# Router chain, base products and gate products of a latent-attention kernel moved among the steps of its first iteration

**Profiler page.** The page is one execution under the profiler, slowest core; times in us unless marked ns, Lnnn a source line. Parts: engine busy times, 40 slices in busy tenths (PEclk is TensorE's granted clock), DMA queues, the critical chain, the costliest instruction groups (busy, mean ns, idle before and its releaser), DMA issues. The chain is left out here.

```text
span 534.9 us, 10996 instructions
## 1 busy us (share of the span) xinstructions
PE 478.9 (90%) x3088; PEld 371.7 (69%) x3088; DVE 417.5 (78%) x1315; ACT 388.0 (73%) x1080; POOL 389.6 (73%) x336
## 2 busy tenths in 40 slices
PE   4889889997999898989999899989998899899877
PEld 3777667765776676757776777668766787677554
DVE  5787768568887887778788778888788878788876
ACT  3665267469778877788788778887888868888740
POOL 0456647546899988987787778776878588778892
PEclk9999969998999999999999999999999989999999
DMA  7641056635878677658876786778677897787663
GB/s 267 202 117 37 0 108 129 119 65 112 191 139 144 119 179 151 139 110 192 166 142 129 177 178 131 143 163 180 129 143 156 203 218 142 145 185 120 113 127 143
DMA packets 197794, 76.90 MB, mean 144 GB/s; under 512 B 172928, under 2 KB 189952, under 8 KB 197632
## 3 DMA queue, kind: packets, MB, share of 16 engines
q1 hardware_dynamic: 197328, 75.54, 66.3%
q10 hardware_dynamic: 432, 1.00, 0.5%
HBM read 24.60 MB, written 2.10 MB: 50 GB/s over the span
## 5 line engine op out<-in xcount | busy, mean ns | idle before, releaser
L689 ACT ACTIVATE probsHL<-bank,rinv 128x128 f16<-128x128 f32 (+3 forms) x256 | 134.9, 527 | 64.9 <-DVE rinv L1062 51.7
L1054 DVE SCALAR_TENSOR_TENSOR probsHL<-bank,rinv,probsHL 128x128 f16<-128x128 f32 (+3 forms) x256 | 139.6, 545 | 46.1 <-ACT probsHL L689 43.1
L1046 DVE CUSTOM_DVE_ANT_0 bank<-bank,mask 128x128 f32<-128x128 f32 (+3 forms) x256 | 125.6, 491 | 21.0 <-PE bank L504 20.8
L843 POOL TENSOR_TENSOR ql<-q,qh 128x512 fp32r<-128x512 f32 x64 | 82.4, 1288 | 74.0 <-ACT qh L672 74.0
L678 ACT ACTIVATE bank<-bank,nmax 128x128 f32<-128x128 f32 (+3 forms) x256 | 128.1, 500 | 7.1 <-DVE nmax L1046 6.6
L504 PE MATMUL bank<-kTh,qh 128*128 128x128 f32 (+3 forms) x256 | 98.7, 385 | 29.2 <-DVE probsHL L1054 27.7
L504 PEld LDWEIGHTS bank<-kTh,qh 128*128 128x128 f32 x256 | 48.6, 190 | 69.8 <-DVE probsHL L1054 49.6
L796 POOL TENSOR_TENSOR q<-q,CQ 64x512 f32<-64x512 f32 x60 | 77.0, 1283 | 23.4 <-DMA qs<-q 18.9
L504 PE MATMUL bank<-kTl,qh 128*128 128x128 f32 (+3 forms) x256 | 83.8, 327 | 0.0
L504 PE MATMUL bank<-kTh,ql 128*128 128x128 f32 (+3 forms) x256 | 83.7, 327 | 0.0
L799 POOL TENSOR_TENSOR q<-q,qs 64x512 f32<-64x512 f32 x60 | 76.6, 1277 | 4.7
(11 more groups left out here) (120 smaller groups left out, 887.0 us busy)
## 6 DMA issues: line engine op xcount, KB each, us to landing
Wbuf<-in_wp SPq DMA_DIRECT2D x64, 144.0 KB, 3.1
qs<-q SPq DMA_DIRECT2D x120, 64.0 KB, 2.4
Wbuf<-in_wp SPq DMA_DIRECT2D x64, 112.0 KB, 2.8
xin<-in_x SPq DMA_DIRECT2D x8, 256.0 KB, 4.8
probsT<-probsHL SPq DMA_TRANSPOSE x128, 3.9
xres<-in_x SPq DMA_DIRECT2D x8, 256.0 KB, 3.1
out<-acc SPq DMA_DIRECT2D x8, 256.0 KB, 2.0
Wbuf<-in_wb SPq DMA_DIRECT2D x1, 1024.0 KB, 9.6
```

The costliest lines, as they stand in the source:

```text
L689: act.activation(PN[n // 2 % 4][:, f:f + w], sBank[n % 4][:, 0:w], ACT.Identity, scale=rinv[:, n // 2 % 4, n % 2:n % 2 + 1]).then_inc(s_ph, 1)
L843: pool.tensor_tensor(ql[u % 4][:, :], q32[u % AHEAD][:, :], qh[u % 4][:, :].bitcast(f32), ALU.subtract)\
L1046: dve.tensor_tensor_reduce(sBank[n % 4][:, 0:w], sBank[n % 4][:, 0:w], mask[:, S - w:S], 1.0, -MASKED, ALU.add, ALU.min, nmax[:, n % 8:n % ...
L1054: dve.scalar_tensor_tensor(out=dst[:, f + w:f + 2 * w], in0=sBank[n % 4][:, 0:w], scalar=rinv[:, n // 2 % 4, n % 2:n % 2 + 1], in1=dst[:, ...
```

**Starting point.**

- median of three executions: 536.88 us (535.06 to 537.56)
- profiled execution: its own time / its span: 536.67 us / 534.9 us
- TensorE busy: 478.9 us (90%)
- VectorE busy: 417.5 us (78%)
- ScalarE busy: 388.0 us (73%)
- GpSimd busy: 389.6 us (73%)
- mean granted TensorE clock: 0.98

**Reference program.**

```python
xn = _layernorm(x)
# s: latent attention of xn
q = _rms_norm(xn @ wq_a.T, q_norm_w) @ wq_b.T           # 32 heads of 128 + 64 (rotated)
kv = xn @ wkv_a.T                                       # latent 64 + rotated key 64
kv_up = _rms_norm(kv_c, kv_norm_w) @ wkv_b.T            # k_nope, v of each head
probs = softmax(where(causal, (q_nope k_nope + q_pe k_pe) * scale, min))
s = (probs @ v) @ wo.T
# g: gate from a base product and the low-rank products of two of 8 experts
topk_p, topk_i = top_k(softmax(xn @ W_router.T), 2)
w = sum(one_hot(topk_i) * topk_p / sum(topk_p))
h = einsum('td,erd->ter', xn, lora_A)
g = silu(xn @ W_base.T + b_base + einsum('ter,eor,te->to', h, lora_B, w) * 2)
return x + s * g
```

**Change tried.** Base products of tiles 2 and 3 go from before step 0 to after steps 1 and 5, into the bank of the latent output, which the first product of probabilities with latents uses later. The third score comes right after the second. VectorE's router chain goes into steps 1 and 3, the exponential of it on ScalarE to step 2, the weighting on GpSimd to step 4. The fillers "ffn" become first and second halves of the base products (tiles 4 to 7, drained by one VectorE addition each) and low-rank products alone (tiles 0 to 3), spread over steps 2 to 29; the transposes of the weighted hidden values go from steps 4 and 5 to 9 and 10. ScalarE's tanh of the gate goes from steps 22 to 29 to steps 24 to 31, in another order of tiles. The zeroing of acc is dropped, and its first addition is a copy.

```diff
--- before.py
+++ after.py
@@ -83,10 +83,8 @@
         out.append(("A", pair + 2))
     if qt == 3 and UPI * it + s // 4 + AHEAD < NU:
         out.append(("q", UPI * it + s // 4 + AHEAD))
-    if s in (4, 5) and it == 0:
-        out.append(("HT", s - 4))
-    if s in FFN_STEPS and it == 0:
-        out.append(("ffn", FFN_STEPS.index(s)))
+    if it == 0:
+        out += GATE_STEPS.get(s, [])
     if s in OUT_STEPS and (it or s >= SPI - 2):
         out.append(("out", NT * (it if s >= SPI - 2 else it - 1) + OUT_STEPS.index(s)))
     if s in M_STEPS:
@@ -95,7 +93,9 @@
 
 
 AHEAD = 4
-FFN_STEPS = [8, 10, 12, 13, 14, 16, 18, 20]
+GATE_STEPS = {2: [("first", 4)], 4: [("first", 5)], 6: [("first", 6)], 9: [("HT", 0)], 10: [("HT", 1)], 13: [("second", 4)], 14: [("lora", 0)], 16: [("lora", 1)], 17: [("second", 5)], 18: [("first", 7)], 21: [("second", 6)], 22: [("second", 7)], 26: [("lora", 2)], 29: [("lora", 3)]}
+BASE_STEPS = [1, 5]
+TANH = [0, 1, 4, 5, 6, 7, 2, 3]
 OUT_STEPS = [30, 2, 5, 6, 10, 13, 16, 18]
 M_STEPS = [21, 25]
 PV_STEPS = [1, 4]
@@ -212,10 +212,12 @@
         s_T = [sem(f"probs_transposed{i}") for i in range(4)]
         s_rc, s_ri = sem("row_sums_inverted"), sem("row_scales_ready")
         s_PV, s_oh, s_o = sem("latent_out"), sem("latent_out_high"), sem("latent_out_split")
-        s_acc0 = sem("acc_zeroed")
         s_pm, s_fx, s_xr, s_out = (sem("sum_gated"), sem("residual_added"), sem("x_reloaded"), sem("stored"))
         s_lg = sem("last_product_gated")
         s_base, s_based = sem("base_psum"), sem("base_drained")
+
+        def base_bank(t):
+            return tBank[t] if t < 2 else oBank
 
         def unit_of(n):
             return n // NQ
@@ -346,7 +348,7 @@
                             load(p + 2, kind, j)
                 if n // SPI == RELOAD and n % 2 and n % SPI < 2 * NT:
                     t = n % SPI // 2
-                    sp.wait_ge(s_drained, DR["ffn", NT - 1])
+                    sp.wait_ge(s_th, NT)
                     sp.dma_start(xres[:, t, :], x_t[:, t, :]).then_inc(s_xr, 16)
             for t in range(NT):
                 sp.wait_ge(s_drained, DR["out", NT * (NI - 1) + t])
@@ -475,19 +477,33 @@
                     pe.wait_ge(s_wbl, KD)
                     pe.wait_ge(s_prc, NT)
                 if t >= 2:
-                    pe.wait_ge(s_based, t - 1)
-                base_products(tBank[t % 2], t, True).then_inc(s_base, 1)
-
-            def linear(it, t):
-
-                dst = ring_slot(it, ("ffn", t))
-                if t == 0:
-                    pe.wait_ge(s_drained, DR["HT", 1])
-                if t >= NB:
-                    base_products(dst, t, False)
-                pe.matmul(dst[:, :], hwT[:, t, :], lbT[:, :], start=(t < NB), stop=True).then_inc(s_full, 1)
-
-            fill = {"HT": lora_transposes, "ffn": linear, "A": absorb, "q": query, "M": merge, "out": out_project}
+                    pe.wait_ge(s_based, t)
+                base_products(base_bank(t), t, True).then_inc(s_base, 1)
+
+            def half_base(dst, t, half, last):
+                n, tok = 0, slice(t * P, (t + 1) * P)
+                for k in range(2 * half, 2 * half + 2):
+                    for a, b in three:
+                        mm = pe.matmul(dst[:, :], (xTh, xTl)[a][:, k, tok], (wbh, wbl)[b][:, k, :],
+                                       start=(n == 0), stop=(last and n == 5))
+                        n += 1
+                return mm
+
+            def first_half(it, t):
+                half_base(ring_slot(it, ("first", t)), t, 0, True).then_inc(s_full, 1)
+
+            def second_half(it, t):
+                dst = ring_slot(it, ("second", t))
+                half_base(dst, t, 1, False)
+                pe.wait_ge(s_drained, DR["HT", 1])
+                pe.matmul(dst[:, :], hwT[:, t, :], lbT[:, :], start=False, stop=True).then_inc(s_full, 1)
+
+            def lora(it, t):
+                dst = ring_slot(it, ("lora", t))
+                pe.wait_ge(s_drained, DR["HT", 1])
+                pe.matmul(dst[:, :], hwT[:, t, :], lbT[:, :], start=True, stop=True).then_inc(s_full, 1)
+
+            fill = {"HT": lora_transposes, "first": first_half, "second": second_half, "lora": lora, "A": absorb, "q": query, "M": merge, "out": out_project}
 
 
             def scores(it, n):
@@ -510,6 +526,8 @@
                 b = ob % B
                 for j in (half, half + 2):
                     pe.wait_ge(s_T[j], W(it, 16 * (ob + 1), 16 * OPI))
+                if ob == 0 and half == 0:
+                    pe.wait_ge(s_based, NB)
                 if ob >= 1 and half == 0:
                     pe.wait_ge(s_o, W(it, ob, OPI))
                 q0 = 2 * half
@@ -565,16 +583,17 @@
             key_query_transposes(6)
             key_query_transposes(7)
             scores(0, 1)
+            pe.wait_ge(s_based, 1)
+            scores(0, 2)
             base(1)
             pe.wait_ge(s_qkl, NT)
             query(0, 2)
             query(0, 3)
-            base(2)
-            base(3)
-            pe.wait_ge(s_based, NB)
-            scores(0, 2)
+            pe.wait_ge(s_based, 2)
             for s in range(SPI):
                 step(0, 0, s)
+                if s in BASE_STEPS:
+                    base(2 + BASE_STEPS.index(s))
             with pe.Fori(1, NI - 1) as i:
                 for s in range(SPI):
                     step(i, 1, s)
@@ -749,17 +768,18 @@
             exps(0, 0)
             exps(0, 1)
             high_query(0, 1)
-            act.wait_ge(s_ed, 1)
-            act.activation(eg[:, :], gap[:, :], ACT.Exp).then_inc(s_ex, 1)
             high_probs(0, 0)
             def gate_tanh(t):
-                act.wait_ge(s_drained, DR["ffn", NT - 1])
+                act.wait_ge(s_drained, max(DR["second", NT - 1], DR["lora" if t < NB else "second", t]))
                 act.activation(tanh[:, t, :], gate[:, t, :], ACT.Tanh, scale=0.5).then_inc(s_th, 1)
 
             for s in range(SPI):
                 step(0, 0, s)
-                if 22 <= s < 22 + NT:
-                    gate_tanh(s - 22)
+                if s == 2:
+                    act.wait_ge(s_ed, 1)
+                    act.activation(eg[:, :], gap[:, :], ACT.Exp).then_inc(s_ex, 1)
+                if s >= SPI - NT:
+                    gate_tanh(TANH[s - SPI + NT])
             with act.Fori(1, NI - 1) as i:
                 for s in range(SPI):
                     step(i, 1, s)
@@ -804,12 +824,12 @@
 
             def complete_gate(i):
 
-                t = i // 2
+                t = TANH[i // 2]
                 if i % 2 == 0:
-                    pool.wait_ge(s_th, t + 1)
+                    pool.wait_ge(s_th, i // 2 + 1)
                     pool.tensor_tensor(tanh[:, t, :], tanh[:, t, :], gate[:, t, :], ALU.mult).then_inc(s_tg, 1)
                 else:
-                    pool.wait_ge(s_tg, t + 1)
+                    pool.wait_ge(s_tg, i // 2 + 1)
                     pool.tensor_tensor(gate[:, t, :], gate[:, t, :], tanh[:, t, :], ALU.add).then_inc(s_g, 1)
 
             def gate_sum(t):
@@ -850,7 +870,7 @@
                 if u == 1:
                     pool.wait_ge(s_ql, 1)
                 if u == 2:
-                    pool.wait_ge(s_hw, 1)
+                    pool.wait_ge(s_ql, 2)
                 pool.wait_ge(s_qc, u + 1)
                 pool.tensor_tensor(qs[i][KL:P, :], qs[i][KL:P, :], SQ[KL:P, :], ALU.mult).then_inc(s_qv, 1)
                 pool.wait_ge(s_qv, u + 1)
@@ -877,10 +897,12 @@
             finish_rope(1)
             low_query(0, 1)
 
-            pool.wait_ge(s_wt, 1)
-            pool.tensor_tensor(hw[:, :, :].rearrange("p t (e r) -> p (t e) r", e=NE),
-                               pr[:, :, cH:cH + NE * R].rearrange("p t (e r) -> p t e r", e=NE),
-                               oh[:, 0, :, :].unsqueeze(3).to_broadcast([P, NT, NE, R]), ALU.mult).then_inc(s_hw, 1)
+            def hidden():
+                pool.wait_ge(s_wt, 1)
+                pool.tensor_tensor(hw[:, :, :].rearrange("p t (e r) -> p (t e) r", e=NE),
+                                   pr[:, :, cH:cH + NE * R].rearrange("p t (e r) -> p t e r", e=NE),
+                                   oh[:, 0, :, :].unsqueeze(3).to_broadcast([P, NT, NE, R]), ALU.mult).then_inc(s_hw, 1)
+
             finish_rope(2)
             finish_rope(3)
 
@@ -888,6 +910,8 @@
                 for kind, i in fillers(k, s):
                     if kind == "A":
                         rope_weights(it, i)
+                if k == 0 and s == 4:
+                    hidden()
                 if k == 0 and s in (1, 4):
                     low_query(it, 2 + s // 4)
                 for kind, i in fillers(k, s - 1) if s else fillers(k - 1, SPI - 1) if k else ():
@@ -983,21 +1007,22 @@
                     dve.wait_ge(s_full, r + 1)
                     dve.tensor_copy(hwT[:, 4 * i:4 * i + 4, :], src[:, :].rearrange("p (t c) -> p t c", t=4))\
                        .then_inc(s_drained, 1)
-                if kind == "ffn":
```

(74 more changed lines are left out.)

**Predicted.** The prediction took TensorE's queue to set the pace of steps 9 to 20, and both TensorE's and VectorE's queues to be nearly full in the first steps; -6.2 + 3.7 - 3.0 = -5.5 us gave 531.4 us, range 526.5 to 536.0.

**Outcome.** Faster: a run takes 1.5% less time than it did.

The changed kernel takes 527.55 us (median of four executions, 526.9 to 528.57), the kernel before 536.04 us (four, 535.06 to 537.56). The ratio is 0.9845, 95% interval 0.9814 to 0.9875: 8.3 us or 1.55% faster (536.04 x 0.0155). The profiled execution took 527.93 us, its span is 525.9 us, 9.0 us less than before.

The account below looks back on a forecast made before the run.

Parts of the forecast that it names:

- First term: Before step 0: with the third score sooner, queries 2 and 3 end near 56.3 us and step 0 starts 6.2 us earlier.
- Second term: Steps 0 to 9: added TensorE and VectorE work makes them 3.7 us longer, 22.5 instead of 18.8 us.
- the allowance of 3.1 us on top: Steps 0 to 8: 22.5 us allowed against 19.4 us of TensorE work, as both queues are then nearly full.
- Third term: Steps 9 to 29: they lose 4.1 us of products and gain the transposes, 3.0 us shorter.
- The strongest objection: First steps: VectorE's router chain and drains delay every score, 8 us add in full and again, 540 us; slower given 0.09.
- The later iterations should stay as they are: Iterations after the first: claimed to stay as they are, with no term in the sum.

**Why the prediction was right, and where its terms were off.**

The forecast was faster by 5.5 us, 531.4 us in a range of 526.5 to 536.0; the kernel became faster and took 527.55 us, 8.5 us less by the medians. The direction and the mechanism held, the size was short by about a third.

**Main cause.** TensorE's products were taken from where TensorE set the pace (the start before step 0, and steps 9 to 21, busy all the time) and put where it waited for VectorE's probabilities or ran at half clock (steps 0 to 9). That those steps had room is shown by a run of the kernel before with 24 spare products, 5.5 us, added there: 537.5 beside 537.15 us, ratio 1.0015 (0.9992 to 1.0038), and in a second pair of traces 16.4 instead of 16.3 us for steps 0 to 9. Each half of the change gains alone: with the first halves of the gate products taken out of the first steps and the products made whole again later, the kernel took 533.56 us (ratio 0.9925), with base products, router chain and third score back before step 0 it took 532.5 us (0.9909), against 0.9845 for both.

How the room divides between waits and half clock is not fixed. TensorE runs 3088 products in either kernel; against the first trace of the kernel before the changed kernel has 6.4 us less busy time and 2.6 us less idle time, against a second trace 2.7 and 6.0. The clock has a share of its own in the times: of 22 executions of the kernel before, the seven with mean clocks of 0.977 to 0.983 took 538.0 us on average, the six with 0.989 to 0.993 took 536.1. By an estimate from these, the changed kernel's mean of 0.996, against 0.986 for the 22, goes with some 2 of the 8.5 us.

**First term: step 0 starts 6.2 us sooner.** Measured 6.6 us (62.53 to 55.90). Right: base products of two tiles and the wait for their drains left the path to step 0.

**Second term: steps 0 to 9 become 3.7 us longer (18.8 to 22.5).** Measured 19.9 us, 1.1 longer. This is the term that was mis-sized most: 2.6 of the 4.2 us by which the lead (how much sooner a step's score starts than in the kernel before) at step 29, 9.7 us, exceeds the forecast 5.5. TensorE's load was sized well, 19.4 us worked out and 19.0 busy. What failed is the allowance of 3.1 us on top, for two queues that are both nearly full: TensorE waited 0.87 us. VectorE became 5.3 us busier (12.6 to 17.8) and not 8; the router chain, put at some 5 us, takes 3.6 (60.1 to 62.1 and 65.5 to 67.2 us). The 18.8 us to start from were partly chance: they came from a trace with 10.2 us of half clock in that stretch, and a second trace of the same kernel had 3.4 us of it and took 16.3 us. Against that one the increase is 3.6 us, close to the 3.7, but by luck: the 22.5 us were 2.6 too many all the same. What sets the 19.9 us is in the main TensorE's load, 19.0 of it. VectorE is close behind: with the three first halves (4.1 us) taken out these steps still took 19.5 us, with TensorE waiting 1.64 and 1.70 us for VectorE's low probabilities, and 3.4 us at half clock.

**Third term: steps 9 to 29 become 3.0 us shorter.** Measured 4.2 us (47.5 to 43.3) against the first trace, 3.9 against the second. TensorE was busy for 31.18 us without a gap from step 9 to 21 before; now that takes 23.35 us, and steps 21 to 29, which took in two second halves with their low-rank products and one low-rank product more, 20.0 instead of 16.3. The estimate counted only the difference in products. In the second trace, at full clock from step 9 to 29, waits and products can be told apart (stretch and length; busy us and instructions of TensorE's matmuls and weight loads, VectorE, ScalarE, GpSimd; granted clock, DMA share, GB/s):
```profile
78.60:125.80 47.20, 43.85 (x274) 31.84 (x272) 32.20 (x99) 30.95 (x82) 28.43 (x24) 1.00 0.51 101
125.80:134.00 8.20, 5.86 (x23) 4.74 (x22) 6.23 (x20) 5.97 (x17) 6.43 (x6) 0.79 0.82 176
```
TensorE's busy time fell by 3.3 us (43.85 to 40.51), close to the forecast 3.0, and its idle time by 0.6 (3.35 to 2.79). The first trace had half clock from 124 to 127.4 us besides.

**Left out of the sum: steps 29 to 32.** In the second trace the half clock came a little later, at 130.1 us, and these three steps took 8.2 us (the second line above) against 5.9 in the changed kernel; in the first trace, at full clock there, they took 6.0. Against the second trace the sum is -6.4 + 3.6 - 3.9 - 2.3 = -9.0 us at step 32, as the spans have it (534.6 to 525.9: 8.7). A trace of the kernel with spare products, at full clock there, took 6.7 us, so some 1.6 of the 2.3 go with the clock. What the dropped memsets of VectorE (0.48 us each, eight of them in steps 22 to 29) give was not isolated.

**The strongest objection** was that VectorE's router chain and drains delay every score of the first steps by 8 us. TensorE waited 0.87 us there; the steps became 1.1 or 3.6 us longer, by the trace compared with, for 8.4 us more products, and the start had gained 6.4 to 6.6. Putting the chain alone back ahead of the third row maximum gave 530.43 us, a ratio of 0.9883 (0.984 to 0.9925), 1 us later by the trace: its place matters little, and by the intervals it is not told from nothing.

**"The later iterations should stay as they are"** held: the lead is 9.7 us at step 29 and between 9.1 and 10.8 us afterwards.

Of the Trainium skill, "Perfetto Trace Analysis", Identifying the Most-Contended Engine, says that busy time of matmuls is not a good measure of how near TensorE is to its limit. The trace agrees in that, though not by the reason given there, that pipelined instructions look smaller in a trace. Here the busy share looks too large: steps 0 to 9 show TensorE busy 15.1 of 18.8 us (81%) in the first trace of the kernel before, and 5.5 us more products fitted in where only 3.7 us were idle, since a busy microsecond at half clock holds half the work (at 70 us a product of 512 columns follows the one before it after 0.43 us, at 90 us after 0.23).

**What to carry to other kernels.**

Before moving work between stages, measure the room: add the same work a second time, with nothing reading it, where it would go. If that is free, what it takes from a stage in which the engine has no gap can be gained. Here the spare work went in as whole products of 2.75 us a tile; that cutting products in halves helps was not shown. Take stage lengths from two traces when the granted clock differs from 1 in one of them. Add up the moved work of every engine, and do not add a large allowance on top where the sums still fit: here the first steps ended with TensorE busy 19.0 and VectorE 17.8 of 19.9 us, and 0.9 us of waits.

**What the hardware showed unexpectedly.**

The clock's falls are partly chance: the same kernel had 10.2 us at 1.2 GHz between 60 and 80 us in one trace and 3.4 us in another, with TensorE waiting 3.7 and 3.8 us in steps 0 to 9. Where it waited 1.7 us or less in these steps (the changed kernel, both traces with spare products, the changed kernel with base products, router chain and third score back before step 0) the clock stayed at 2.4 GHz; with the first halves of the gate products taken out of them, waiting 3.3 us, 3.4 us were at half. With the router chain alone put back it waited 2.4 us, all near the start, and the clock stayed up; and in steps 21 to 29 of the second trace of the kernel before it waited 3.4 us and the clock stayed up too. Of the Trainium skill, "TensorE: Matmul & The Clock Gate", Part 1, says of a kernel's start that the number of slowed products varies from run to run of one kernel. The two traces show as much in the middle of a kernel.

What a fall costs depends on where it lands. Steps 21 to 32 of the kernel before took 22.3 us with a fall of 3.4 us from 124.0 us (first trace) and 23.9 us with one from 130.1 us (second trace); with the spare products in earlier steps and no fall here they took 22.3 us. So the one fall cost nothing and the other 1.6 us.
